# A gate with its weights held in the array, turned back half an item later

## What was changed

`ga` now holds the gate's weights (80 columns) in the array and passes 512 rows, four matmuls in place of sixteen; its result is 80 x 512. ScalarE copies that to `gt`. A new step `gb` turns `gt` back with four transposes into the same bank, and ScalarE copies it to `gcopy` as before. In the order of steps `gb` stands about half an item after `ga` beside attention, after the next item's `up` in the projection, and one item later in the tail; the picks follow it. `gt` lies in the memory of `us` and the start of `gcopy`.

```diff
@@ projection
+            if usual == "F" and f == 5:
+                put(("gb", ready))
             if usual == "F" and f == 7:
                 put(("pi", ready))
             down(0)
@@ attention, part 1 of an item
                 if f == at[2] + 1:
-                    put(("pick", ready, 1))
+                    put(("pick", ready, 0))
                 if f == at[2] + 2:
-                    put(("pick", ready, 3))
+                    put(("pick", ready, 2))
@@ attention, part 3 of an item
                 put(("ev", i))
                 turned_out(s, taken)
+                if f == at[2]:
+                    put(("gb", ready))
                 down(1)
-                if f == at[2]:
-                    put(("pick", ready, 0))
                 if f == at[2] + 1:
-                    put(("pick", ready, 2))
+                    put(("pick", ready, 1))
+                if f == at[2] + 2:
+                    put(("pick", ready, 3))
@@ tail
-                       6: [("pick", third, 0), ("pick", third, 1)], 7: [("pick", third, 2), ("pick", third, 3)]}, first)
+                       6: [("gb", third), ("pick", third, 0), ("pick", third, 1)], 7: [("pick", third, 2), ("pick", third, 3)]}, first)
-                      6: [("ga", last), ("pick", last, 0), ("pick", last, 1)], 7: [("pick", last, 2), ("pick", last, 3)]}, -1)
+                      6: [("ga", last)], 7: [("gb", last)] + [("pick", last, part) for part in range(4)]}, -1)
@@
-ALONE = ("tn", "ga", "pi", "mt", "ot", "ott", "opj")
+ALONE = ("tn", "ga", "gb", "pi", "mt", "ot", "ott", "opj")
@@
+        gt, _ = place("gt", [GW, CW], F32, us_at)
@@ ScalarE
                     if n > 1:
                         act.wait_ge(pick_done, NPICK * (n - 1))
+                        act.wait_ge(pickt_done, n - 1)
+                    nc.scalar.activation(gt[:], ps[0:GW, BANK[(what, *a)], :], ACT.Copy).then_inc(gt_done, 1)
+                elif what == "gb":
+                    n = N("gb", a[0])
+                    act.wait_ge(gturn_done, n)
                     nc.scalar.activation(gcopy[:], ps[:, BANK[(what, *a)], 0:CT * GW].rearrange("p (t g) -> p t g", t=CT), ACT.Copy
                                          ).then_inc(gatec_done, 1)
@@ TensorE, the bank's wait
                     elif what == "ga":
+                        pe.wait_ge(gt_done, N(what, *a))
+                    elif what == "gb":
                         pe.wait_ge(gatec_done, N(what, *a))
@@ TensorE
-                    for i in range(CT):
-                        for m in range(KT):
-                            for h in range(2):
-                                last = mm(ps[:, bank, GW * i:GW * i + GW], t[h][:, m, P * i:P * i + P], ga[:, m, :],
-                                          start=i == 0 and m == 0 and h == 0, stop=m == KT - 1 and h == 1, skip_group_check=True)
-                    last.then_inc(gate_done, 1)
+                    for m in range(KT):
+                        for h in range(2):
+                            last = mm(ps[0:GW, bank, :], ga[:, m, :], t[h][:, m, :], start=m == 0 and h == 0, stop=m == KT - 1 and h == 1)
+                    last.then_inc(gate_done, 1)
+                elif what == "gb":
+                    pe.wait_ge(gt_done, N("gb", *a))
                     for i in range(CT):
+                        last = nc.tensor.transpose(ps[:, bank, GW * i:GW * i + GW], gt[:, P * i:P * i + P], ident[0:GW, 0:GW])
+                    last.then_inc(gturn_done, 1)
```

More of the change, by code:

```diff
@@ L661, in attention_ffn_kernel @@
         ust = keep("ust", [UROWS, CW], F32R)
+        us_at = -(-top[0] // 32) * 32
         us = keep("us", [P, CT, UROWS])
         gcopy = keep("gcopy", [P, CT, GW])
+        gt, _ = place("gt", [GW, CW], F32, us_at)
         uall = keep("uall", [P, CT, E + ER])
@@ L766, in attention_ffn_kernel @@
         half_done, down_done, sum_done = sem("half_done"), sem("down_done"), sem("sum_done")
-        gate_done, gatec_done, pick_done = sem("gate_done"), sem("gatec_done"), sem("pick_done")
+        gate_done, gt_done, gturn_done = sem("gate_done"), sem("gt_done"), sem("gturn_done")
+        gatec_done, pick_done = sem("gatec_done"), sem("pick_done")
         pickt_done, ust_done = sem("pickt_done"), sem("ust_done")
```

## The program it belongs to

```
# L0_attn: xn = ln(x); q, k, v = split(xn @ w_in.T + b_in); 16 heads of 16
# every 8th query attends to all keys, every other row only to itself
x = x + attn(...) @ w_out.T + b_out
x = x + gelu(ln(x) @ w1.T + b1) @ w2.T + b2          # the "M" blocks
x = layernorm(x_in + x)

# L0_ffn                                              # the "F" blocks
logits = x @ gate_W.T + gate_b                        # 8 logits
top1 = argmax(softmax(logits))
base = x @ wi_W.T + wi_b
lora_i = (x @ lora_A[i].T) @ lora_B[i].T              # i = 0..7, rank 4
out = where(top1 == i, relu(base + lora_i) @ wo_W.T + wo_b)
x = layernorm(x + out)
```

## The kernel as it stood

| | |
|---|---|
| time, median of 3 | 1451.54 us (1450.45 to 1452.65) |
| the profiled execution's own time | 1452.35 us |
| its span | 1450.6 us |
| granted TensorE clock, mean | 0.993 |
| TensorE busy (PE) | 1404.0 us, 97% |
| VectorE busy (DVE) | 846.5 us, 58% |
| ScalarE busy (ACT) | 721.7 us, 50% |
| GpSimd busy (POOL) | 649.0 us, 45% |
| chain that ended last | PE 78%, DVE 11%, POOL 5%, issue 2%, ACT 1%, DMA 1% |

### Profiler output for the unedited kernel

One profiled execution on the slowest core, in us unless ns is written; L12 is line 12 of the kernel. 1 busy time (PEld: TensorE's weight loads), 2 busy tenths in 40 slices (PEclk: granted clock), 3 DMA queues, 4 the chain that ended last, 5 costly groups with the idle time before them and its releaser, 6 DMA issues.

```text
span 1450.6 us, 26449 instructions
## 1 busy us (share of the span) xinstructions
PE 1404.0 (97%) x10167; PEld 1063.0 (73%) x10167; DVE 846.5 (58%) x1792; ACT 721.7 (50%) x1071; POOL 649.0 (45%) x533
## 2 busy tenths in 40 slices
PE   6889999999999999999999999999999999999997
PEld 4778655678888766668888866666888875557996
DVE  7747676636656666555647575763566556762332
ACT  3444555554444555554444555555344455555442
POOL 4554321338754414145865431333776441132755
PEclk9899999999999999999999999999999999999999
DMA  7464123215561222212682213220556212310100
GB/s 251 158 177 103 50 51 66 55 41 190 186 163 44 58 59 50 55 44 81 205 211 69 76 31 79 55 55 16 166 188 166 87 38 50 79 26 23 52 15 30
DMA packets 91393, 130.50 MB, mean 90 GB/s; under 512 B 8314, under 2 KB 68180, under 8 KB 88148
## 3 DMA queue, kind: packets, MB, share of 16 engines
q1 hardware_dynamic: 91268, 128.82, 32.2%
HBM read 68.08 MB, written 60.57 MB: 89 GB/s over the span
## 4 chain that ended last, share of the span: by engine, by line
PE 78%; DVE 11%; POOL 5%; issue 2%; ACT 1%; DMA 1%; SPq 0%; POOLq 0%; DVEq 0%; ACTq 0%
PE ps L1550 19%; PE ps L1551 16%; PE ps L1552 16%; PE ps L1739 9%; PE ps L1728 6%; PE ps L1713 4%; DVE mx L1428 3%; PE ps L1787 2%; DVE stats L1302 2%; PE ps L1775 2%; PE ps L1809 2%; POOL rows L1034 2%; PE ps L1745 1%; PE ps L1671 1%; DVE xn L1390 1%
## 5 line engine op out<-in xcount | busy, mean ns | idle before, releaser
L1428 DVE TENSOR_REDUCE mx<-ps 128x2 f32<-128x1024 f32 x256 | 311.1, 1223 | 189.9 <-PE ps L1713 188.3
L1157 ACT ACTIVATE prob<-ps 128x1024 f32<-128x1024 f32 x256 | 261.8, 1023 | 139.1 <-PE ps L1728 138.8
L1049 POOL TENSOR_TENSOR hid1l<-gel,hid1h 128x512 fp32r<-128x512 f32 x85 | 111.3, 1310 | 207.1 <-ACT hid1h L1199 206.9
L1049 POOL TENSOR_TENSOR hid2l<-gel,hid2h 128x512 fp32r<-128x512 f32 x85 | 111.4, 1311 | 201.6 <-ACT hid2h L1199 201.6
L1049 POOL TENSOR_TENSOR hid0l<-gel,hid0h 128x512 fp32r<-128x512 f32 x86 | 112.5, 1308 | 194.2 <-ACT hid0h L1199 194.2
L1191 ACT ACTIVATE gel<-ps,cols 128x512 f32<-128x512 f32 x128 | 88.1, 688 | 181.0 <-PE ps L1552 169.9
L1739 PE MATMUL ps<-prob,vals 128*32 128x256 f32 x2048 | 163.6, 391 | 0.0
L1193 ACT ACTIVATE gel<-ps 128x512 f32<-128x512 f32 x128 | 76.5, 598 | 170.6 <-PE ps L1809 170.6
L1728 PE MATMUL ps<-qslot,kslot 50*128 50x256 f32 x1024 | 128.9, 330 | 1.8 <-ACT prob L1157 1.8
L1728 PEld LDWEIGHTS ps<-qslot,kslot 50*128 50x128 f32 x1024 | 76.2, 184 | 66.5 <-issue 46.9
L1713 PE MATMUL ps<-kslot,qslot 48*128 48x512 f32 x512 | 102.3, 410 | 3.5 <-DVE mx L1428 3.0
(11 more groups left out here) (244 smaller groups left out, 3956.5 us busy)
## 6 DMA issues: line engine op xcount, KB each, us to landing
k_d<-kst SPq DMA_DIRECT2D x192, 128.0 KB
kslot<-k_d SPq DMA_DIRECT2D x64, 384.0 KB
xin<-in_L_attn_x SPq DMA_DIRECT2D x32, 256.0 KB, 4.0
rows<-xs_d SPq DMA_DIRECT2D x16, 512.0 KB, 6.0
y_d<-rows SPq DMA_DIRECT2D x15, 512.0 KB, 3.1
rows<-y_d SPq DMA_DIRECT2D x15, 512.0 KB, 4.3
out<-rows SPq DMA_DIRECT2D x15, 512.0 KB, 3.9
xs_d<-xin SPq DMA_DIRECT2D x28, 256.0 KB, 2.7
```

What stands on the lines that cost most here:

```text
L1049: nc.gpsimd.tensor_tensor(hid[i % RING][1][:], gel[i % 2][:], hid[i % RING][0][:], ALU.subtract).then_inc(lo_done, 1)
L1157: nc.scalar.activation(prob[(n - 1) % 2][:].rearrange("p e i q -> p (e i q)"), ps[:, 0:2, :].rearrange("p a n -> p (a n)"), ACT.Exp).then_ ...
L1428: nc.vector.tensor_reduce(best[:, :, j % NQ], ps[:, at:at + 2, :], AX.X, ALU.max).then_inc(maxr_done, 1)
```

## On the chip

Run time went up by 0.92%.

The changed kernel takes 1463.23 us (median of 6 runs, 1459.64 to 1467.26) against 1449.8 us for the kernel before on the same chip (6 runs, 1446.93 to 1452.65). The ratio is 1.0092, with a 95% interval of 1.0078 to 1.0105: 13.3 us more, from 11.3 to 15.2 (each is the ratio less one, times 1449.8).

The account below looks back on a forecast made before the run. TensorE, busy for 97% of the span, was taken to bound the kernel. The terms -5.8 + 4.8 + 0.6 + 2.1 + 0.5 + 0.5 = +2.7 us, taken as 2.4, gave 1453.9 us, eight times in ten between 1449.8 and 1457.2.

Parts of the forecast that it names:

- The step that failed: In the four projections, mt already waits for the gate's copy, which grows: 0.6 us more.
- The saving: At all 16 gates, four matmuls and four turns replace 16 matmuls on TensorE: 0.36 us less a block, 5.8 us in all.
- The shared bank beside attention: At four gates in the first and last attention phase, gb waits until ScalarE has copied mT: 1.2 us each, 4.8 us.
- other use of the bank: The bank taken before the next item may lose 0.5 us.
- The tail: The last block's pick has no slack and its copy comes later: about 2.1 us more; the block before may lose 0.5.
- The route named for the other side: Work ahead of mT moves up, gb waits only 0.3 us, the tail loses 1 us: about 1448.5 us.

## Afterwards

### Why the prediction missed

It forecast 1453.9 us, between 1449.8 and 1457.2, 2.4 us more than before. The kernel took 1463.23 us, 13.3 us more than the one before by the ratio (11.3 to 15.2). Slower was the likelier of its two directions (0.42 against 0.11), but the largest of its three chances, 0.47, lay on a change within 0.2%, and the loss was 0.9%. One step was missing.

**The main cause.** In the projections and the tail, the stages without attention beside them, the turn of the picked values (`pi`) has a fixed place in TensorE's order, and the pick ahead of it now ends too late for it. The gate's result goes from TensorE to ScalarE, back to TensorE and to ScalarE again before VectorE may start, and TensorE has other work between. TensorE waits 10.3 us for the pick at six places, where it waited 0.2 us. With the new gate at these six places alone the kernel took 1457.62 us, 8.3 us more than before; with the new gate only at the ten places beside attention, 3.6 us more. With the same work and only the four projection gates put one item earlier, the kernel took 1452.11 us, which takes back 11.2 us of the loss. Not all of that is the pick's: with the old gate the same move took 3.2 us off the kernel before.

**The step that failed.** "In the four projections mt already waits for the gate's copy, which grows: 0.6 us" stood for all that happens there. The growth of that wait was right: 2.1 to 2.7 us. But the slack between pick and `pi` was worked out for the tail only. It could be read from the kernel before: in its first projection the gate starts at 150.5 us, the pick ends at 158.3 and `pi` starts at 160.2, 1.9 us of slack. The new order spends it: the first gate starts at 152.9, `gcopy` at 157.04 (4.2 us behind it, where it was 2.0), and the pick itself grows from 5.3 to 6.3 us. It ends 11.0 us behind the gate's start, where it was 7.8. The rows of the kernel before (start us, us, engine):

```profile
150.52 0.19 PEld L1787 LDWEIGHTS ps<-ga,turned1h 128*128 128x128 f32 x1
...
152.56 0.44 ACT L1176 ACTIVATE gcopy<-ps 128x320 f32<-128x320 f32 x1 [1.80 <-PE ps L1787]
153.02 0.32 DVE L1342 TENSOR_TENSOR uall<-gcopy 128x160 f32<-128x160 f32 x1 [2.28 <-ACT gcopy L1176]
...
158.23 0.07 DVE L1359 MEMSET us<- 128x8 f32 x1
...
160.19 0.60 PE L1793 MATMUL ps<-ident,us 128*98 128x128 f32 x4
```

In the changed kernel `pi` waits 1.59 us at each of the four, 6.4 us in all: the largest missing term.

**Why the pick grew.** The timeline of the changed kernel, VectorE and GpSimd in the first projection:

```profile
158.07 1.30 POOL L1057 TENSOR_TENSOR hid0l<-gel,hid0h 128x512 fp32r<-128x512 f32 x1 [2.63 <-ACT hid0h L1212]
158.09 0.19 DVE L1357 TENSOR_REDUCE pickm<-uall 128x4 f32<-128x32 f32 x1
158.31 1.11 DVE L1359 TENSOR_TENSOR picke<-uall,pickm 128x32 f32<-128x32 f32 x1
...
161.03 1.43 POOL L1057 TENSOR_TENSOR hid1l<-gel,hid1h 128x512 fp32r<-128x512 f32 x1 [1.66 <-ACT hid1h L1212]
161.19 1.32 DVE L1363 TENSOR_TENSOR picke<-picke,pickm 128x32 f32<-128x32 f32 x1
```

Where they are not held, these two operations take 0.19 us. (The first is held at 10 of the 16 gates of the changed kernel, the second at 5, the four of the projections among them each time.) Each of the two shown starts while GpSimd makes a low half, and ends within 0.1 us of it (159.42 against 159.37, 162.51 against 162.46). Before, one operation of this pick was held like this (1.22 us), now two are. The Trainium skill, page "SBUF — State Buffer", section "SBUF: two separate sides", says that VectorE, in a two-port mode or with two SBUF inputs against a GpSimd operation that reads SBUF, and GpSimd take one pair of ports under an exclusive lock, and the loser is blocked for the whole instruction. These rows agree in the main: an operation of 0.19 us ends just behind the low half, though by 0.05 us and not by the whole of its own time, and the ends recorded for GpSimd are rough. With the projection gates one item earlier, the second operation takes 0.19 us again (at 152.91) and the first is still held (1.10 us). No run here moved GpSimd's work away, so the part of the wait that comes from it is read from the trace and not shown by an experiment.

**The saving.** 0.36 us a gate was put down, 5.8 us in all; the lengths in the trace give 0.34 us and 5.4 us, and beside attention, where `gb` waits for nothing, the way from `ga` to `pi` is 0.36 us shorter (32.57 and 32.21 us). With the new form at 14 gates and most of its waits moved away the kernel took 1444.68 us, and the old form with the same earlier projection gates took 1447.95 us. The four-matmul gate is the cheaper one for TensorE. The Trainium skill, page "TensorE: Matmul & The Clock Gate", section "LDWEIGHTS (loading the stationary operand)", gives about P / 1.2 ns to load P columns, an estimate of 107 ns for 128. The old gate's matmuls of 80 columns started 0.11 us apart, which agrees with it if the load and not the rows sets the pace; in the trace each of these loads has a record of 0.19 us, and the records overlap.

**The shared bank beside attention.** For `mt` between the two halves of the gate 4.8 us were forecast and 3.7 us measured: the mechanism was right and its size 30% too large. For other use of the bank 0.5 us stood; `gb` waited 2.4 us for the copy of the attention's output (otok) at four other gates. That the turn of the attention output takes the same slot when nothing else does was not looked for. With `gb` behind 0.7 us of other matmuls beside attention, the kernel took 1457.69 us, 4.5 us less than with the change as it was; the intervals of the two just overlap.

**The tail.** 2.1 us were put down for the last block and 0.5 for the one before it; `pi` waits there 2.49 us, less 0.2 before, and 1.45 us. Nothing was put down for the granted clock, which was 0.50 for some 3 us behind the longer of these waits; that cost 0.9 us more.

With the measured sizes the sum is -5.4 + 3.7 + 2.4 + 0.6 + 3.7 + 6.4 = +11.4 us. In the two traces the kernel grew by 12.5 us behind the start of the first gate; the 0.9 us at the lower clock bring the sum to 12.3. The measured 13.3 us has an interval of 11.3 to 15.2, so what is left, 1 us, can't be told from noise. The route named for the other side, a `gb` wait of only 0.3 us, did not occur.

### What to carry to other kernels

When a step is split into two with a copy by another engine between, the busy time of the engines says little: follow the result to the place where it must be back, in every stage of the kernel, and compare its new arrival with the slack there before. Where the order of work is fixed, an arrival that is late by 1.6 us costs about 1.6 us each time even on an engine that is otherwise 96% busy, and moving the start of the chain one item ahead can be worth more than the saving that was the point. Look also at what else uses the same bank between the two halves; 0.7 us of other matmuls ahead of the second half took 4.3 us of 6.1 off the waits.

### What the runs showed of the hardware

The 80 x 512 copy to `gt` takes ScalarE 0.59 us and the 128 x 320 copy to `gcopy` 0.44 us: the gate costs it 1.03 us where it cost 0.44. Its busy share stays at 50% (721.7 and 729.5 us), so the work itself does not hold the kernel up; the longer copy does, where `mt` waits for it (2.1 to 2.7 us in all).

The granted clock was seen to fall behind a single wait of TensorE. In the four profiled executions where the last `pi` waited 2.49 us, it was 0.50, 0.54 and 0.54 over the 3 us behind the wait in three (the changed kernel, the one with earlier projection gates, the one with `gb` behind `dn`), and 35.5, 35.6 and 35.6 us passed from this `pi` to the end of the span. In the fourth (the new gate in the projections and the tail only) it stayed at 1.00 and 34.5 us passed, as in the four executions where this `pi` waited 0.2 us (34.5 to 34.6). So such a wait can cost its own length and another 1 us, and does not always; what decides it stays open.

The time ahead of the first gate varies from run to run more than the effects looked for. In the profiled executions the first gate, in the same place of the order, starts at 150.52 us in the kernel before, 152.87 in the changed one, 148.24 with the new gate beside attention only, 145.27 with it in the projections and the tail only, and 152.87 with `gb` behind `dn`. In the changed kernel TensorE waited 2.6 us there for one DMA (`vecs`) and in the kernel before not at all. Two single spans can't be compared to better than several us here; the medians over 4 to 17 runs and the stretches behind the first gate can.
